# Squares of keys and queries on ScalarE, and the causal mask laid before the scores, in a decoder of two layers

**Profiler page.** How to read it: one execution, slowest core, us unless ns; L and a number is a source line. 1 busy time by engine, 2 the same in 40 slices (tenths; PEclk the granted TensorE clock), 3 DMA queues, 4 the chain that set the end, 5 groups by cost and what they waited for, 6 DMA issues and landing times.

```text
span 696.0 us, 11930 instructions
## 1 busy us (share of the span) xinstructions
PE 647.4 (93%) x4216; PEld 439.0 (63%) x4216; DVE 463.0 (67%) x1298; ACT 380.3 (55%) x1099; POOL 192.9 (28%) x231
## 2 busy tenths in 40 slices
PE   7999999999999999879986879899999999999996
PEld 4676776766767667657663656665767677745543
DVE  2978786875898988988985568684324363584502
ACT  4766566666566766646762466676344345343311
POOL 1221111365565756855134034100000000100101
PEclk9999999999999999999997999999999999999999
DMA  9300000000000000000000000930000000000000
GB/s 283 104 1 1 2 1 1 2 1 1 0 1 2 1 1 1 1 1 2 1 1 1 0 1 2 323 130 1 1 1 0 2 1 1 0 1 0 16 0 15
DMA packets 12729, 15.78 MB, mean 23 GB/s; under 512 B 2168, under 2 KB 9216, under 8 KB 12288
## 3 DMA queue, kind: packets, MB, share of 16 engines
q1 hardware_dynamic: 12384, 14.88, 6.5%
q10 hardware_dynamic: 288, 0.16, 0.1%
HBM read 14.51 MB, written 0.52 MB: 22 GB/s over the span
## 4 chain that ended last, share of the span: by engine, by line
PE 72%; DVE 18%; ACT 6%; issue 2%; POOL 1%; DMA 0%; POOLq 0%; DVEq 0%; SPq 0%; ACTq 0%
PE ring L839 8%; PE ptb L850 8%; PE obank L943 7%; PE ring L916 7%; PE ptb L931 6%; PE ring L868 5%; PE obank L951 4%; PE misc L986 3%; DVE arena L1339 3%; ACT arena L640 3%; PE misc L896 3%; DVE arena L1322 3%; PE misc L897 2%; PE ring L858 2%; PE ring L750 2%; PE ptb L703 2%
## 5 line engine op out<-in xcount | busy, mean ns | idle before, releaser
L640 ACT ACTIVATE arena<-ring,arena 128x256 f32<-128x256 f32 x256 | 129.0, 519 | 5.3 <-DVE arena L1322 5.2
L1339 DVE TENSOR_SCALAR arena<-arena 128x256 f32<-128x256 f32 x256 | 90.7, 399 | 0.0
L1322 DVE TENSOR_REDUCE arena<-ring 128x4 f32<-128x1024 f32 x56 | 68.3, 1220 | 28.6 <-PE ring L916 28.5
L1298 DVE COPY arena<-ptb 128x512 f32<-128x512 f32 x128 | 81.9, 681 | 0.0
L943 PE MATMUL obank<-arena 128*64 128x256 f32 x512 | 72.1, 404 | 3.9 <-ACT arena L616 3.9
L916 PE MATMUL ring<-arena 64*128 64x256 f32 x512 | 73.5, 406 | 0.8 <-ACT arena L640 0.6
L931 PE MATMUL ptb<-ident,arena 128*128 128x128 f32 x512 | 67.8, 276 | 3.2 <-DVE arena L1298 1.8
L578 ACT ACTIVATE arena<-ring,arena 128x512 f32<-128x512 f32 x64 | 42.4, 688 | 49.7 <-PE ring L839 48.5
L931 PEld LDWEIGHTS ptb<-ident,arena 128*128 128x128 f32 x512 | 59.4, 142 | 7.3 <-issue 2.3
L850 PEld LDWEIGHTS ptb<-arena 128*128 128x128 f32 x512 | 59.1, 192 | 3.9 <-issue 3.3
L850 PE MATMUL ptb<-arena 128*128 128x128 f32 x512 | 60.0, 275 | 0.0
(11 more groups left out here) (242 smaller groups left out, 1147.7 us busy)
## 6 DMA issues: line engine op xcount, KB each, us to landing
arena<-in_M_w_dram SPq DMA_DIRECT2D x16, 256.0 KB, 3.8
arena<-in_F_h_dram SPq DMA_DIRECT2D x2, 1024.0 KB, 7.9
arena<-in_B_wkv_dram SPq DMA_DIRECT2D x1, 1024.0 KB, 9.8
arena<-in_F_w_dram SPq DMA_DIRECT2D x3, 256.0 KB, 5.4
rows<-in_rows_dram SPq DMA_DIRECT2D x1, 612.0 KB, 8.5
arena<-in_A_wv_dram SPq DMA_DIRECT2D x1, 512.0 KB, 5.9
x_res<-in_x_dram SPq DMA_DIRECT2D x1, 512.0 KB, 8.5
ctx_tok<-in_ctx_dram SPq DMA_DIRECT2D x1, 512.0 KB, 9.6
```

The costliest lines, as they stand in the source:

```text
L640: ins = nc.scalar.activation(probs[g % 4][:, c, h, :], ring[:, ring_at["S", g, h] % RING, c * S:(c + 1) * S], ACT.Exp, bias=negmax[:, i, q ...
L1298: nc.vector.tensor_copy(probsT[g % 2][:, :, :, c * P:(c + 1) * P].rearrange("p h k q -> p (h k) q"), ptb[:, c, :].rearrange("p (k q) -> p ...
L1322: ins = nc.vector.tensor_reduce(dst[:, i1, q1, :, :].rearrange("p c h -> p h c"), ring[:, r:r + 2, :].rearrange("p h (c k) -> p h c k", c= ...
L1339: ins = nc.vector.tensor_scalar(a, a, rsum[:, i, q, k // 2, k % 2:k % 2 + 1], None, ALU.mult)
```

**Timings so far.**

| what | us |
|---|---|
| median of 3 runs | 696.67 |
| lowest and highest | 695.58, 698.36 |
| the profiled execution, total | 697.76 |
| its span, from the first to the last instruction | 696.0 |
| TensorE matmuls busy | 647.4 |
| VectorE busy | 463.0 |
| ScalarE busy | 380.3 |
| GpSimd busy | 192.9 |

**Computes.**

```
x = ln(x + attention(x))                 # 16 heads of 64            "self attention"
x = ln(x + cross(x, ctx))                # 16 heads of 64, below     "cross attention"
x = ln(x + ffn(x))                       # causal attention, 16 heads of 8 ("narrow attention"),
                                         # then a mixture of 8 experts of 512
x = ln(x + attention over the batch(x)); x = ln(x + gated(x, ctx)); x = ln(x + mlp(x))

cross:   q = ln(x) @ Wq;  k, v = split(ln(ctx) @ Wkv);  a learned null key and value are appended
         q = q / max(|q|, 1e-12) * q_scale;  k = k / max(|k|, 1e-12) * k_scale     # per head of 64
         out = ln(softmax(8 * q @ k.T) @ v @ Wo)
causal:  softmax(where(key <= query, q @ k.T / sqrt(8), -inf)) @ v
```

**Patch.** ScalarE now squares each piece of keys and queries itself, from the bank of `ring`, just before it copies the piece; `ksq` holds four pieces instead of two. GpSimd's two squares are gone, with the waits that stood before them. ScalarE's square of a key piece waits for the sum of the same piece of the batch before (for the first batch's first two pieces for the null key, whose scratch lies in the same buffer), its first query piece for the sums of squares of the batch before. The sums and all else keep their steps.

In the narrow attention the mask is laid first, over the whole bank: a bf16 mask of 384 columns, zero in the middle block, starts the accumulation, and the scores are added to it. The masks of banks 0 and 1 of the next step are issued before the third tile of transposes of this step, each when the bank's exponentials are done; banks 2 and 3 at the start of the step, and in step 0 all four. VectorE waits for the second scores of a bank instead of for its mask.

```
-        causal, identb = sb("causal", [P, P], BF16), sb("identb", [P, P], BF16)
+        causal, identb = sb("causal", [P, P + S], BF16), sb("identb", [P, P], BF16)
-        ksq, qsq = take([P, 2, H // 2, A]), take([P, PAIRS, S])
+        ksq, qsq = take([P, 4, H // 2, A]), take([P, PAIRS, S])
...
# ScalarE, at the end of a step, for a piece in the bank src
                         if kind == "K":
...
+                            if b >= 1:
+                                act.wait_ge(ksum_part, 4 * b + r - 3)
+                            elif r < 2:
+                                act.wait_ge(null_ready, 1)
+                            nc.scalar.activation(ksq[:, r, :, :].rearrange("p h a -> p (h a)"), src, ACT.Square).then_inc(ksq_ready, 1)
                             nc.scalar.copy(ktok[b % 3][:, c, hf * 512:(hf + 1) * 512], src).then_inc(ring_free, 1)
                         elif kind == "Q":
...
-                            nc.scalar.copy(qT_all[b % 2][:, 2 * r:2 * r + 2, :], src.rearrange("p (a s) -> p a s", a=2)).then_inc(ring_free, 1)
+                            if b >= 1 and r == 0:
+                                act.wait_ge(misc_done, misc_at["sq", b - 1, 0] + 1)
+                            src = src.rearrange("p (a s) -> p a s", a=2)
+                            nc.scalar.activation(qsq[:, 2 * r:2 * r + 2, :], src, ACT.Square).then_inc(qsq_ready, 1)
+                            nc.scalar.copy(qT_all[b % 2][:, 2 * r:2 * r + 2, :], src).then_inc(ring_free, 1)
...
# TensorE, narrow attention
+                def mask(g, r):
+                    if g >= 1:
+                        pe.wait_ge(c_ring_free, G * (g - 1) + r + 1)
+                    nc.tensor.matmul(ring[:, r, 0:SW], identb[:, :], causal[:, :], start=True, stop=False, skip_group_check=True)
...
+                        for r in range(0 if s == 0 else 2, G):
+                            mask(s, r)
                         for c, cols_c in enumerate((slice(0, P), slice(P, SW))):
                             for r in range(G):
-                                if s >= 1 and c == 0:
-                                    pe.wait_ge(c_ring_free, G * (s - 1) + r + 1)
                                 lanes = slice(RG * r, RG * (r + 1))
-                                nc.tensor.matmul(ring[:, r, cols_c], qTc[lanes, b % 2, c * P:(c + 1) * P], kzn[lanes, b % 2, q, 0:(c + 1) * P],
-                                                 start=c == 0, stop=c == 1, skip_group_check=True)
-                        for r in range(G):
-                            nc.tensor.matmul(ring[:, r, :].rearrange("p (x k) -> p x k", k=P)[:, 0:3:2, :], identb[:, :],
-                                             causal[:, :].unsqueeze(1).broadcast_to([P, 2, P]), start=False, stop=True,
-                                             skip_group_check=True).then_inc(c_ring_done, 1)
+                                ins = nc.tensor.matmul(ring[:, r, cols_c], qTc[lanes, b % 2, c * P:(c + 1) * P], kzn[lanes, b % 2, q, 0:(c + 1) * P],
+                                                       start=False, stop=True, skip_group_check=True)
+                                if c:
+                                    ins.then_inc(c_ring_done, 1)
...
+                    if 0 <= s < NGR - 1:
+                        mask(s + 1, 0)
+                        mask(s + 1, 1)
                     if CT <= s < NGR + CT:
                         narrow_tiles(s - CT, 2)
...
# VectorE
-                            nc.vector.tensor_reduce(kss[:, o:o + H // 2], ksq[:, r % 2, :, :], AX.X, ALU.add).then_inc(ksum_part, 1)
+                            nc.vector.tensor_reduce(kss[:, o:o + H // 2], ksq[:, r, :, :], AX.X, ALU.add).then_inc(ksum_part, 1)
...
# GpSimd
-                    for e in ring_extras.get(s - 1, []):
-                        kind, b, r = e
-                        pool.wait_ge(ring_free, ring_at[e] + 1)
-                        if kind == "K":
-                            if r >= 2 or b >= 1:
-                                pool.wait_ge(ksum_part, 4 * b + r - 1)
-                            else:
-                                pool.wait_ge(null_ready, 1)
-                            k2 = ktok[b % 3][:, r // 2, (r % 2) * 512:(r % 2 + 1) * 512].rearrange("p (h a) -> p h a", a=A)
-                            nc.gpsimd.tensor_tensor(ksq[:, r % 2, :, :], k2, k2, ALU.mult).then_inc(ksq_ready, 1)
-                        else:
-                            if b >= 1 and r == 0:
-                                pool.wait_ge(misc_done, misc_at["sq", b - 1, 0] + 1)
-                            q2 = qT_all[b % 2][:, 2 * r:2 * r + 2, :]
-                            nc.gpsimd.tensor_tensor(qsq[:, 2 * r:2 * r + 2, :], q2, q2, ALU.mult).then_inc(qsq_ready, 1)
```

More of the change, by code:

```diff
@@ L183, in decoder @@
         nkr, nks = take([P, A]), take([P, 1])
-        wtmp = ksq[:, :, :, :].rearrange("p i h a -> p (i h) a")
+        wtmp = ksq[:, 0:2, :, :].rearrange("p i h a -> p (i h) a")
         lst, lmv = take([P, CB, 6]), take([P, 2, CB, 2])
@@ L1460, in _ @@
                 ch.step(nc.gpsimd.memset(causal[:, :], 0.0))
-                nc.gpsimd.affine_select(out=causal[:, :], in_=causal[:, :], compare_op=ALU.is_ge, fill=MASKED,
-                                        base=0, pattern=[[-1, P]], channel_multiplier=1)
+                for k in (0, 2):
+                    nc.gpsimd.affine_select(out=causal[:, k * P:(k + 1) * P], in_=causal[:, k * P:(k + 1) * P], compare_op=ALU.is_ge, fill=MASKED,
+                                            base=0, pattern=[[-1, P]], channel_multiplier=1)
                 nc.gpsimd.tensor_copy(identb[:, :], ident[:, :])
```

**Estimate beforehand.** TensorE, busy 647.4 of 696.0 us, was taken as the bound, so only its waits count. Squares -3.05 and masks -0.7 sum to -3.75, taking the median from 696.67 to 692.9 us, range 689.8 to 697.5.

**Effect.** New time over old: 0.9924, so faster.

| | before | after |
|---|---|---|
| median of 6 runs each, us | 696.36 (694.68 to 698.36) | 690.71 (689.77 to 693.75) |
| profiled execution, us (its span) | 697.76 (696.0) | 689.77 (687.8) |

The ratio after to before is 0.9924, with the interval 0.9899 to 0.995: faster by 5.65 us in the medians, 5.3 us by the ratio. The prediction had 692.9 with 689.8 to 697.5.

What follows compares the result with a forecast made beforehand.

Steps and rivals of the forecast that it cites:

- The burst: Batch 3: five back-to-back GpSimd products become three scalings, two VectorE slots fewer; exponentials about 2.5 us earlier, -2.5 in all.
- the sign: Batch 3: L902 would wait about 2 us behind L602 instead of 2.57 + 1.46 at L1009.
- that of L1009: Batch 3: L1009's 1.46 us wait for the query square goes, not added because L902 behind L602 is late next.
- The step that failed: GpSimd's queue: power L1534 and layer norms start up to 1 us earlier; nobody waits for them.
- the count of -0.35 for batch 1: Batch 1: four slots become three (-1.0), square at 190.0 gone (-0.1), key piece ahead of L602 +0.58 plus rest; L902 moves -0.35.
- A gain used up: Batch 2: about 0.7 us of L1267 wait gained, used up one step on by L594 behind the square: 0.
- ScalarE's piece: Each square of 128x512 takes between 0.46 and 0.69 us of ScalarE's queue, taken as 0.58.
- Rival 3: Cross stage: ScalarE becomes late, L943 pays 0.58 a piece; all 20 give 704.5, decisive from 13 in full; chance 0.10.
- The masks: Narrow attention: -0.05 us in ten steps, -0.2 in three, +0.4 in step 0; sum -0.7, bounds -2 and +1.5.
- Rival 2: Batch bursts stay as bad; only the shift at 283.8 and the mask remain, 695.5 us; chance 0.22.
- rival 4: ScalarE: Square needs another table, two loads put 2.57 us on each of 32 pieces, about 740 us; chance 0.03.
- Rival 1: Near 304 to 308 us the clock follows: shorter wait spares the half-clock fall, 1.6 us more, 690.8; chance 0.22.

Runs made afterwards that it cites:

- e6_both: Changed kernel with all squares on ScalarE, plus 32 unused products of the same size on GpSimd at the old places; 699.39 us, ratio 1.0034 to before.
- e3_queries: Kernel before with only the query squares moved to ScalarE, masks as before; 691.73 us, ratio 0.9915 to before.
- e10_nowait: Kernel before, squares kept on GpSimd, key squares given four pieces so they wait for sums one batch older; 695.85 us, ratio 0.9987.
- e4_keys: Kernel before with only the key squares moved to ScalarE, masks as before; 696.87 us, ratio 0.9988 to before.
- e7_twice: Changed kernel with each square done twice on ScalarE, first into an unused buffer; 693.25 us, ratio 0.9933 to before.
- e8_late: Changed kernel with each square a step later, out of the copy in SBUF; 691.03 us, ratio 0.9915 to before.
- e11_mixed: Changed kernel with masks 0 and 1 ahead of the scores, masks 2 and 3 behind them in the old form; 686.98 us, ratio 0.9844.

**Why the prediction held, and where it did not.**

**Direction and size.** Forecast -3.75 us, measured -5.65 in the medians. The traces without the clock's 1.59 give -5.8 for the squares and about -0.5 behind the cross attention, -6.3. The direction was right; in the medians the forecast was a third short of what was measured. Place by place:

| place | forecast | measured |
|---|---|---|
| batch 0 | +0.1 | under 0.1 |
| batch 1 (steps 35 to 38) | -0.35 | -0.88 |
| batch 2 (steps 43 to 46) | -0.3 | -0.84 |
| batch 3 up to the burst (50 to 52) | -0.45 | -1.81 |
| batch 3, the burst (53, 54), without the clock | -2.05 | -2.20 |
| masks, all behind group 64 | -0.7 | -0.45 to -0.54, part of it the clock |

**The burst** was read rightly, and so was what is late next. The timeline of after, batch 3, against the earlier trace rows:

```profile
283.94 0.60 ACT L665 ACTIVATE arena<-ring 128x512 f32<-128x512 f32 x1
...
284.41 0.59 ACT L666 COPY arena<-ring 128x512 f32<-128x512 f32 x1
...
285.29 0.44 PE L917 MATMUL misc<-ident,arena 128*128 128x128 f32 x2 [0.82 <-ACT arena L594]
...
291.07 3.09 POOL L1558 TENSOR_TENSOR arena<-arena 128x512 f32<-128x512 f32 x3
...
292.06 1.21 DVE L1354 TENSOR_SCALAR arena<-arena 128x256 f32<-128x256 f32 x1
293.18 1.00 DVE L1368 TENSOR_TENSOR arena<-arena 128x4 f32<-128x4 f32 x1
...
294.55 0.21 ACT L637 ACTIVATE arena<-arena 128x4 f32<-128x4 f32 x1 [3.27 <-DVE arena L1371]
...
296.83 0.38 ACT L602 COPY arena<-misc 128x256 f32<-128x256 f32 x1
...
297.26 0.44 PE L917 MATMUL misc<-ident,arena 128*128 128x128 f32 x2 [1.92 <-ACT arena L602]
```

Three scalings on end are left, they hold VectorE as five did (1.21 and 1.00), the wait of L1009 for a query square is gone, and TensorE then waits 1.92 for L602, about the 2 us named as the sign. That this gain must not be added to that of L1009 was right: e6_both keeps -1.53 at step 53, where that wait stood, and gives back +1.04 at step 54.

**The step that failed**, the largest one, is the sentence that the power and the layer norms start up to 1 us earlier in GpSimd's queue and nobody waits for them. Not the square but its wait for VectorE's sums held the queue, so they start by 3 us and more earlier, and their being late had a price: they ran on VectorE's scalings. At step 51 the square of the queries taken away alone gives -0.79 (e3_queries), for which I had -0.8; the wait taken away alone gives the whole -2.05 (e10_nowait, e4_keys). The 1.25 between them was not in the sum. The waits of GpSimd in before have the row (who for whom, us in total, times, longest):

```profile
POOL arena L1522 <- DVE arena L1404: 34.2, 8, 8.9
```

I read this engine's idle time as costing nothing and did not ask what stood behind the wait. Step 35 was also not in the count of -0.35 for batch 1: its -0.46 comes with each cure alone (e3_queries, e4_keys, e10_nowait), as at step 43.

**A gain used up.** At batch 2 I had 0.7 from the shorter wait for L1267 and let the wait for L594 use up all of it; it was -0.79 and +0.41. The same place in batch 3 was right (+0.40 where I had 0.35).

**ScalarE's piece.** 0.58 forecast, 0.47 measured (283.94 to 284.41), close to the lower bound of 0.46. It costs TensorE only where L594 or L602 is late, as said. In the cross attention the matmuls of L943 (now L958) wait for ScalarE at one place, 0.16 us, as before. Rival 3 needed 13 of 20 pieces to pay in full; e7_twice shows four.

**The masks.** The mechanism of the step was right to 0.01 us (1.85 and 1.84 from exponential to minimum). The sum was not: its own working gives 0.02 us a step (428.56 against 428.58), as measured (5.06 to 5.04), where it then counts 0.05 in ten steps, and the masks ahead of step 0 took 0.76 and not 0.4. Over the whole of the narrow attention nothing was gained, and what lies behind it is mixed with the clock. That the total comes within 0.25 of the forecast is luck.

**The rivals.** Rival 2 (the burst stays) is refuted by the three scalings above; rival 4 by the table loads, which did not grow, so what the Trainium skill (ScalarE: Activation LUTs, "Table sets: the hidden batching unit") leaves out of its list of functions common to all sets did not matter here: Square ran beside Exp and the copies with no load. Rival 1 (the clock follows) came true in the profiled execution and put 1.59 us on it, but it isn't shown that the change brings it: e3_queries, e8_late and e11_mixed have waits of 1.92 us or more behind L602 there, as after has, and the half clock too. The mean clocks above say that it may have become rarer. The median lies where rival 1 put it (690.8; its own 1.6 us give 691.3), and the ledger without the clock accounts for all of it.

**What to carry to other kernels.**

On an engine with an in-order queue, an instruction that waits is also a wait for all that stands behind it, even where the engine is mostly idle: look for what it delays and what that then runs beside, not only at its own time. A GpSimd product from SBUF to SBUF costs VectorE a slot when it meets instructions on SBUF and nothing when it meets reads of PSUM, so its place matters more than its length. And before something is moved ahead of a critical instruction, see which of its own waits come along: with half of the masks moved the kernel was 3.7 us faster in the medians than with all of them moved.

**What the runs showed that I had not expected.**

- Products on end on GpSimd hold VectorE's work in SBUF one slot each of 1.00 us, and in each slot one such instruction gets through, whatever its size: 0.99 or 1.00 us for 4 elements, 1.14 to 1.21 for 256. Copies from PSUM (1.28 for two beside the product at 292.66) were not held. The Trainium skill (SBUF — State Buffer, "SBUF: two separate sides") has it that whichever starts first keeps the shared pair for its whole instruction and the other blocks; the 1.21 beside a product agrees for SBUF operands, and the 1.28 shows a copy out of PSUM outside it.
- Removing a wait can lengthen a step: +1.27 and +0.60 us in e10_nowait, by two products that then stand on end.
- The same instructions with the same 2.08 us of work in 4 us got 1.00 or 0.57 of the clock in the next 4, worth 1.59 us in a kernel of 690.
- Square of 128x512 from PSUM on ScalarE: 597 ns, 0.47 to 0.48 us of the queue, against 687 ns for the activation with a bias that I had used as its nearest row.
